# A Mamba-2 and mixture-of-experts layer on 8 cores: scan chunks of 64 tokens, a series on GpSimd, weight loads in pieces

**Trace summary.** How to read it: one execution, slowest core, us unless ns; L and a number is a source line. 1 busy time by engine, 2 the same in 40 slices (tenths; PEclk the granted TensorE clock), 3 DMA queues, 4 the chain that set the end, 5 groups by cost and what they waited for, 6 DMA issues and landing times.

```text
span 314.1 us, 6410 instructions; the slowest of 8 cores (311.3 to 314.1 us)
## 1 busy us (share of the span) xinstructions
PE 283.7 (90%) x2429; PEld 176.2 (56%) x2429; DVE 222.9 (71%) x462; ACT 205.5 (65%) x389; POOL 154.6 (49%) x176
## 2 busy tenths in 40 slices
PE   0788497879679999999999999999999999999995
PEld 0545494425244664554454444788776666466884
DVE  3648829888994443879679654788999598974453
ACT  1436755718999756889878754877896689970000
POOL 3425630056476535895198747656684620540300
PEclk9999859979999999999999999999999999998999
DMA  7997720000000000000101006962211110000001
GB/s 196 312 345 262 220 64 2 0 0 4 0 1 2 2 0 2 0 1 2 67 2 58 0 19 164 341 187 36 36 36 17 23 36 2 0 0 2 0 0 68
DMA packets 8254, 19.69 MB, mean 63 GB/s; under 512 B 1040, under 2 KB 5792, under 8 KB 7328
## 3 DMA queue, kind: packets, MB, share of 16 engines
q1 hardware_dynamic: 8224, 19.29, 20.8%
HBM read 18.23 MB, written 1.05 MB: 61 GB/s over the span
## 4 chain that ended last, share of the span: by engine, by line
PE 69%; DVE 20%; DMA 4%; issue 3%; SPq 1%; ACT 1%; DVEq 0%; POOL 0%; POOLq 0%; ACTq 0%
PE bank L649 13%; PE bank L650 13%; PE bank L651 13%; PE bank L1061 9%; DMA xbc<-w_x 4%; PE bank L922 3%; PE bank L687 2%; PE bank L747 2%; DVE xbc L1864 2%; PE bank L907 2%; PE bank L845 2%; PE bank L859 2%; PE bank L869 2%; PE bank L760 1%; DVE gu_l L1541 1%
## 5 line engine op out<-in xcount | busy, mean ns | idle before, releaser
L1061 PE MATMUL bank<-gu_l,xbc 128*128 128x256 f32 x128 | 28.6, 384 | 0.0
L649 PE MATMUL bank<-xh,gu_h 128*128 128x512 f16 (+1 forms) x68 | 26.6, 391 | 2.0 <-DVE arena L1650 2.0
L1061 PEld LDWEIGHTS bank<-gu_l,xbc 128*128 128x128 f32 x128 | 24.4, 192 | 4.4 <-issue 1.0
L650 PE MATMUL bank<-xl,gu_h 128*128 128x512 f16 (+1 forms) x68 | 26.5, 390 | 0.0
L651 PE MATMUL bank<-xh,gu_l 128*128 128x512 f16 (+1 forms) x68 | 26.3, 387 | 0.0
L1407 POOL TENSOR_TENSOR arena<-arena 128x512 f16<-128x512 f32 (+1 forms) x9 | 10.4, 1158 | 31.9 <-ACT arena L1179 31.9
L1402 POOL TENSOR_TENSOR arena<-arena 128x512 f32<-128x512 f32 x15 | 19.1, 1274 | 12.9 <-DVE arena L1650 11.6
L1895 DVE SCALAR_TENSOR_TENSOR wd_l<-bank,gv,wd_l 128x256 f32<-128x256 f32 x32 | 14.0, 479 | 14.1 <-PE bank L1061 13.3
L1121 ACT ACTIVATE late<-bank,late 128x512 f32<-128x512 f32 x23 | 17.9, 778 | 7.8 <-PE bank L651 5.4
L1648 DVE SCALAR_TENSOR_TENSOR late<-bank,late 128x509 f32<-128x509 f32 x23 | 17.0, 740 | 8.0 <-ACT arena L1122 7.8
L1864 DVE SCALAR_TENSOR_TENSOR xbc<-xbc,parm,bank 128x128 f32<-128x128 f32 x64 | 17.9, 341 | 6.6 <-PE bank L922 6.6
(11 more groups left out here) (285 smaller groups left out, 810.1 us busy)
## 6 DMA issues: line engine op xcount, KB each, us to landing
xbc<-w_x SPq DMA_DIRECT2D x4, 640.0 KB, 9.6
xbc<-w_down SPq DMA_DIRECT2D x1, 2176.0 KB, 9.8
arena<-c_rows SPq DMA_DIRECT2D x32, 64.0 KB, 2.7
gu_l<-w_out SPq DMA_DIRECT2D x1, 2048.0 KB, 11.7
gu_h<-w_z SPq DMA_DIRECT2D x1, 2048.0 KB, 17.5
xbc<-w_gu SPq DMA_DIRECT2D x1, 1152.0 KB, 22.5
arena<-x SPq DMA_DIRECT2D x2, 512.0 KB, 8.2
xbc<-w_gu SPq DMA_DIRECT2D x1, 1024.0 KB, 14.7
```

Source lines behind the costliest of these rows:

```text
L649: mm(o, wh, rh, start=start, stop=False)
L650: mm(o, wh, rl, start=False, stop=False)
L1061: last = mm(b[:, j * D:(j + 1) * D], xbc[:, n, span(2 * k + j)], wo[:, n, :], start=n == 2 * g, stop=n == 2 * g + 1)
```

**Timings so far.**

| | before |
|---|---|
| time, median of 3 | 317.6 us (317.39 to 318.14) |
| profiled execution | 315.91 us, span of its core 314.1 us |
| TensorE busy | 283.7 us (90%) |
| VectorE busy | 222.9 us (71%) |
| ScalarE busy | 205.5 us (65%) |
| GpSimd busy | 154.6 us (49%) |
| chain that ended last | TensorE 69%, VectorE 20%, DMA 4%, issue 3% |

**Task.**

```python
xn = layernorm(x)                                     # x: 4 x 1024 x 256
zxbcdt = (xn @ W_in + b_in) * mup_vector              # z 2048, x 2048, B 256, C 256, dt 32
xBC = silu(conv4(xBC) + conv_b)                       # causal, depthwise, 4 taps
dt = softplus(dt + dt_bias);  a = exp(dt * -exp(A_log))
state[t] = a[t] * state[t-1] + dt[t] * x[t] (outer) B[t]   # 32 heads x 64 x 32
y = state[t] . C[t] + D * x
y = groupnorm(y * silu(z)) * norm_w @ W_out + b_out   # 8 groups, rms
gu = xn @ W_gate_up                                   # shared expert 704, 8 experts of 176, top 2
ffn = sigmoid(xn @ W_sgate.T) * shared + sum_e combine_e * expert_e
out = x + y + ffn
```

**Modification.** The scan's matrices are built for 64 tokens: each chunk of 128 is handled as two halves that lie on the two halves of the partitions, with a state at the end of each. `diff`, `weigh` and `within` lose the block that joins the halves, and go by pairs of groups (16 items for 32). `states` and `new_states` run for seven halves where they ran for three chunks. C times B takes both halves of the partitions of one bank per chunk, in two banks in turn. The time-step series runs on GpSimd, in two instructions for each of VectorE's one. The low halves of two pieces of the experts' weights go to GpSimd. The weights of z and of the output are loaded in four pieces each, six of the eight before the scan. Three of the four `scale out` items stand in MAIN. Both lists have a new order. The decays of the core before are summed with half-chunk weights in `prev_tail`.

```diff
@@ MAIN, SCAN: new orders (cut)
-    ("hidden high", 0), ("dt", 1), ("spread", WDOWN), ("experts", 2), ("feed", 3), ("conv", 2), ("inner", 1),
+    ("split", (WGU, 2)), ("spread", WDOWN), ("experts", 2), ("dt", 1), ("conv", 2), ("hidden low", 0), ("dt", 2),
...
+            for i in range(2):
+                rows_of_z(i)
+                rows_of_out(i)
...
-            def c_times_b(q, b):
...
-                for r in range(4):
-                    c = mm(acc_bank[b][:, span(r)], xbc[:, NX + b, span(q)], cm[:, 4 * b + r, :], start=True, stop=True)
+            def c_times_b(q):
...
+                for b in range(2):
+                    pe.wait_ge(s_cm.sem, s_cm.at((q, b)))
+                    for e in range(2):
+                        half = slice(q * P + e * HALF, q * P + (e + 1) * HALF)
+                        c = mm(acc_bank[q % 2][HALF * e:HALF * (e + 1), b * 4 * HALF:(b + 1) * 4 * HALF], xbc[:, NX + b, half],
+                               cm[:, 4 * b:4 * b + 4, e * HALF:(e + 1) * HALF], start=True, stop=True, skip_group_check=True)
                 c.then_inc(s_g.sem, 1)
...
-                on_diagonal, above, below = [laid[:, r, k, :] for k in range(3)]
-                for e, w in enumerate([[on_diagonal, below], [above, on_diagonal]]):
-                    for to in range(2):
-                        last = mm(b[HALF * to:HALF * (to + 1), :, e, :], w[to], rows[:, :, e, :], start=True, stop=True,
-                                  skip_group_check=True)
+                for k in range(2):
+                    for e in range(2):
+                        last = mm(b[HALF * e:HALF * (e + 1), k, :, :], laid[:, 2 * gg % 4 + k, :], rows[:, :, e, :], start=True,
+                                  stop=True, skip_group_check=True)
...
             def states(q):
...
+                        for e in halves:
+                            rows = slice(HALF * e, HALF * (e + 1))
+                            last = mm(banks[e][S * h:S * (h + 1), g * HP:(g + 1) * HP], bp[rows, g, h, :], x[rows, w:w + HP],
+                                      start=True, stop=True, skip_group_check=True)
...
             def carried(s):
...
+                    for e in range(2):
+                        half = slice(k * P + e * HALF, k * P + (e + 1) * HALF)
+                        for h in (0, 2, 1, 3):
+                            rows = slice(S * h, S * (h + 1))
+                            o = HP * (h % 2)
+                            mm(banks[h // 2][o:o + HP, half], sc[(2 * q + e) % 5][rows, g + k, :],
+                               crep[rows, g + k, e * HALF:(e + 1) * HALF], start=False, stop=True, skip_group_check=True)
...
-                            last = mm(b[HP * e:HP * (e + 1), span(k)],
-                                      xd[:, (4 * (g + k) + h) * HP:(4 * (g + k) + h + 1) * HP],
-                                      mb[(s + k) % 4][:, span(h)], start=False, stop=True, skip_group_check=True)
+                    for o in range(2):
                         for e in range(2):
+                            rows = slice(HALF * e, HALF * (e + 1))
+                            pr = e ^ turn
+                            w = 4 * k + 2 * pr + o
+                            last = mm(banks[pr][HP * o:HP * (o + 1), k * P + e * HALF:k * P + (e + 1) * HALF],
+                                      xd[q % 2][g // 2][rows, w * HP:(w + 1) * HP],
+                                      mb[s // 2 % 2][rows, w * HALF:(w + 1) * HALF], start=turn + k == 0, stop=True,
+                                      skip_group_check=True)
...
                 if what == "pair":
+                    within(2 * p, 0)
                     carried(2 * p)
-                    within(2 * p)
+                    within(2 * p, 1)
...
-                for h in range(4):
-                    ins = fn(lb[s % 4][:, span(h)], b[:, span(h)], ACT.Exp, bias=da_own[:, q, 4 * g + h:4 * g + h + 1])
+                for w in range(8):
+                    part = slice(w * HALF, (w + 1) * HALF)
+                    ins = fn(lb[p % 2][:, part], b[:, part], ACT.Exp, bias=da_own[:, q, 8 * gg + w:8 * gg + w + 1])
...
+            def series_of_steps():
+
+                e, series = ex[:, :, 0:H], exi[:, :, 0:H]
+                done = 1
+                pool.wait_ge(s_square, 1)
+                gp.tensor_scalar(series, e, 1.0 / 15, None, ALU.mult).then_inc(s_series, 1)
+                for k in SERIES:
+                    pool.wait_ge(s_series, done)
+                    gp.tensor_scalar(series, series, 1.0 / k, None, ALU.add).then_inc(s_series, 1)
+                    pool.wait_ge(s_series, done + 1)
+                    gp.tensor_tensor(series, series, e, ALU.mult).then_inc(s_series, 1)
+                    done += 2
...
-                if part == 1:
-                    link(v.tensor_scalar(series, e, 1.0 / 15, None, ALU.mult))
-                    for k in (13, 11, 9, 7, 5, 3):
-                        link(v.scalar_tensor_tensor(series, series, 1.0 / k, e, ALU.add, ALU.mult))
+                    v.memset(carrier[:, :], 0.0).then_inc(s_square, 1)
                 if part == 2:
+                    dve.wait_ge(s_series, SERIES_OPS)
...
-                old, new = [sc[(q + k) % 2][:, :, :] for k in range(2)]
-                link(v.tensor_tensor(new, old, eb[:, :, P - 1:P].broadcast_to([P, G, HP]), ALU.mult))
-                b = taken(("st", q))
-                v.tensor_tensor(new, new, b[:, :].rearrange("p (g w) -> p g w", g=G),
-                                ALU.add).then_inc(d_done.sem, 1)
+                for e in range(2 - (q == Q - 1)):
+                    if q > 1 and e == 0:
+                        dve.wait_ge(d_full.sem, d_full.at(("y", G * (q - 2) + G - 1)))
+                    old, new = [sc[(2 * q + e + k) % 5][:, :, :] for k in range(2)]
+                    at_end = (e + 1) * HALF
+                    link(v.tensor_tensor(new, old, eb[:, :, at_end - 1:at_end].broadcast_to([P, G, HP]), ALU.mult))
+                    b = taken(("st", q, e))
+                    v.tensor_tensor(new, new, b[:, :].rearrange("p (g w) -> p g w", g=G), ALU.add).then_inc(d_done.sem, 1)
+                    dve.wait_ge(d_done.sem, d_done.at(("st", q, e)))
...
-                v.tensor_tensor(mb[s % 4].rearrange("p (h i) -> p h i", h=4),
-                                lb[s % 4].rearrange("p (h i) -> p h i", h=4),
-                                acc_bank[g // 4][:, span(k)].unsqueeze(1).broadcast_to([P, 4, P]),
-                                ALU.mult).then_inc(s_m.sem, 1)
+                v.tensor_tensor(mb[p % 2].rearrange("p (k h i) -> p k h i", k=2, h=4),
+                                lb[p % 2].rearrange("p (k h i) -> p k h i", k=2, h=4),
+                                acc_bank[q % 2][:, 2 * gg * HALF:(2 * gg + 2) * HALF].rearrange("p (k i) -> p k i", k=2)
+                                .unsqueeze(2).broadcast_to([P, 2, 4, HALF]), ALU.mult).then_inc(s_m.sem, 1)
```

More of the change, by code:

```diff
@@ L77 @@
 GU_BLOCKS = NF // PIECES[WGU]
+LAST_OF_PIECE = [GU_BLOCKS * (i + 1) - 1 for i in range(PIECES[WGU] - 1)] + [NF - 1]
 GU_COLS = [GU_BLOCKS * P] * (PIECES[WGU] - 1) + [FI - (PIECES[WGU] - 1) * GU_BLOCKS * P]
@@ L100 @@
 MAIN = [
[L101 to L105, removed]
@@ L111 @@
[L111 to L115, removed]
@@ L116 @@
[L116 to L135, removed]
+    ("high", (WX, 1)), ("high", (WX, 2)), ("add", 0), ("norms", WX), ("own stats", 0), ("low", (WX, 1)), ("conv", 0),
@@ new lines @@
+    ("feed", 0), ("gram part", 0), ("high", (WX, 3)), ("feed", 1), ("silu", 0), ("gram part", 1), ("gram part", 2),
+    ("own norm", 0), ("low", (WX, 2)), ("conv", 1), ("gram", WGU), ("low", (WX, 3)), ("norms", WGU), ("tokens", 1),
+    ("small", 0), ("turn", 0), ("small", 1), ("take small", 0), ("silu", 1), ("turn", 1), ("spread", WGU), ("exp", 0),
+    ("scale", WGU), ("high", (WGU, 0)), ("route", 0), ("gram", WDOWN), ("add", 1), ("route", 1), ("low", (WGU, 0)),
+    ("dt", 0), ("route", 2), ("experts", 0), ("largest", WGU), ("norms", WDOWN), ("hidden high", 0), ("feed", 2),
@@ new lines @@
+    ("split", (WGU, 1)), ("tokens low", 1), ("experts", 1), ("feed", 3), ("tail", 0), ("inner", 0),
+    ("split", (WGU, 2)), ("spread", WDOWN), ("experts", 2), ("dt", 1), ("conv", 2), ("hidden low", 0), ("dt", 2),
+    ("inner", 1), ("split low", (WGU, 1)), ("feed", 4), ("take tail", 0), ("tail decay", 0), ("conv", 3), ("add", 2),
+    ("largest", WDOWN), ("split low", (WGU, 2)), ("split", (WDOWN, 0)), ("experts", 3), ("scale", WDOWN),
+    ("hidden high", 1), ("inner", 2), ("conv", 4), ("feed", 5), ("hidden high", 2), ("split", (WDOWN, 1)),
@@ new lines @@
+    ("two banks", 0), ("add", 3), ("split low", (WDOWN, 0)), ("silu", 2), ("hidden low", 1), ("weigh b", 0),
+    ("add", 4), ("experts", 4), ("inner", 3), ("down", 0), ("states", 1), ("down", 1), ("hidden high", 3),
+    ("hidden low", 2), ("turn", 2), ("add", 5), ("conv", 5), ("split", (WDOWN, 2)), ("inner", 4), ("down", 2),
```

(110 more changed lines are left out.)

128 lines of the change are left out of this document (59 added, 69 removed).

**Forecast.** The prediction took the scan, about 184 to 266 us, to be bound by TensorE, VectorE and ScalarE together. It summed 317.6 - 9 (scan) - 2.5 (series off VectorE's chain) = 306 us, range 298 to 313.

**Effect.** Run time went up by 2.2%.

The change made the kernel slower. It took 323.8 us (median of 5 runs, 323.59 to 326.59) against 317.39 us; the ratio is 1.0219, 95% interval 1.0166 to 1.0273. The profiled execution took 323.59 us, its slowest core 321.8 us.

The account below looks back on a forecast made before the run.

Parts of the forecast that it names:

- It lasts longer on GpSimd but beside other work: Before the scan: the time-step series leaves VectorE's chain, where six steps took 2.5 us, and runs longer on GpSimd.
- the sum's 2.5 us for the first part: Before the scan: 2.5 us taken off because the time-step series leaves VectorE's chain.
- the 2 us more that the prediction gives to the new order of the middle: Before the scan: a gain of 2 us more from the new order of the middle.
- The strongest way to the other side: Longer GpSimd series and new order hold TensorE up 8 us early; doubled state chain eats scan's gain: 320 us; slower 0.08.
- Chunks of 64 halve the within products, 8 us less: TensorE in the scan: half the columns in the within-chunk products, sixteen pairs saving about 0.5 us each, 8 us.
- The other terms of TensorE: Scan: exponent sums 3.5 us and C times B 4.4 us less; four state products and fourth B turn 2 to 3 more.
- VectorE 9 us less: Scan: sixteen weighings (11 us) and three scalings (5 us) go; four state updates (1.4 us each) and a weighted B (1.2) come.
- the 7 us of the forecast: ScalarE in the scan: 128 exponentials at half the columns, from 387 to perhaps 330 ns each, 7 us less.
- The least relieved engine sets the gain, so 9 us: Scan: the least relieved of three engines sets the gain, states follow one another twice as often; 9 us taken.
- Three scalings in the middle have room: VectorE: three scalings (5 us) move from the scan to the middle, where it has room.

**Why the prediction was wrong.**

The prediction was 306 us (298 to 313) with a chance of 0.89 for faster; the kernel took 323.8 us. Two steps failed. GpSimd's new work was put down as lasting longer but beside other work, with nothing for what it does to VectorE: that made the kernel slower than before. And the scan was to give 9 us and gave none on the mean of the cores: without the collision the kernel is still not faster.

The main cause of the measured outcome is a collision of GpSimd and VectorE at 64 us on some of the cores. GpSimd's 4.08 us subtraction for a low half of the experts' weights, which the change gives to it, starts just ahead of VectorE's last time-step instructions; one of these then takes 4.04 or 4.17 us instead of 0.29 or 0.43, TensorE waits 6.1 to 6.4 us for it and its granted clock is 1.2 GHz until 81 or 82 us. Those cores, two of eight in the profiled run, come 8 us late to the scan. With one wait that lets the time steps finish first, the kernel took 1.0086 times the time of before, not 1.0219, and the median core 313.2 us, the same as before the change. With the series moved back to VectorE, which put the collision on all eight cores of the profiled run, the median core took 319.8 us and the kernel 326.5.

The Trainium skill, page "SBUF — State Buffer", section "🔬 SBUF: two separate sides", says that VectorE and GpSimd share a pair of ports as an exclusive lock: whoever starts first has it for the whole instruction, and the other is fully blocked. It names VectorE's two-port modes and its instructions with two SBUF inputs as those concerned. This case agrees: an instruction with two SBUF inputs took 4.17 to 4.19 us instead of 0.43 and a tensor-scalar 4.04 instead of 0.29, and each ended within 0.3 us of GpSimd's. That the tensor-scalar ran in a two-port mode isn't written in the trace; it takes 0.29 us for 256 columns where the one with two inputs takes 0.43. VectorE's instructions that read one operand from a PSUM bank keep their time beside the same subtraction: on core 0 one of the experts' took 0.75 us at 66.52 us, with GpSimd's running from 65.90 to 69.97.

Point by point:

- "It lasts longer on GpSimd but beside other work": the series took 11.5 us there against about 3 us, 0.86 and 0.74 us an instruction. On the five cores with neither the collision nor a late first expert block TensorE's sums for the state before (`prev_tail`) still begin at 66 to 67 us, where it was 73 to 76, and the last expert block at 186 to 187 against 187 to 190. That is 1.7 us on the mean, so the sum's 2.5 us for the first part is nearly right for these cores; the 2 us more that the prediction gives to the new order of the middle are missing from its sum. The strongest way to the other side was put as TensorE held up early by 8 us, by the length of the series; the 8 us came, but from the lock and only on some cores. The step that failed is that GpSimd's new work was costed by its own time and not by what it does to VectorE's: 0.29 us became 4.04, and TensorE waited 6.4 us.
- "Chunks of 64 halve the within products, 8 us less": this term was mis-sized. In the scan of one core they took 17.5 us before and 15.0 after. Each product has half the columns, but there are twice as many, each with half the rows: 512 instructions for 256. One took 64 ns before and takes 24 to 29 ns now, so per pair 1.02 us became 0.8 to 0.9.
- The other terms of TensorE held: exponent sums 10.5 to 6.4 us (forecast 3.5 less), C times B 9.1 to 4.5 (forecast 4.4 less), states 3.3 to 5.8 (forecast 2 to 3 more), what the state brings in 10.7 to 11.1. In sum 8.3 us less, not 13.
- "VectorE 9 us less": it fell by 3 us, from 72.6 to 69.6 in the scan's stretch. The weighings went from 21.3 to 10.9 us, but the state updates took 12.3 us, not 4.1 plus 5.6: some of their instructions last 1.9 us instead of 0.69, and GpSimd is busy beside them. ScalarE fell from 71.4 to 64.1 us, the 7 us of the forecast.
- "The least relieved engine sets the gain, so 9 us": the main wrong term of the sum. By the prediction's own figures the least relieved engine was ScalarE with 7 us; by the measured ones it was VectorE with 3. The gain was 1.8 us on cores with a full clock and none on the mean (90.5 to 90.9 us). From 194 to 222 us the chain of waits runs through ScalarE, GpSimd and VectorE; TensorE, with less to do, idles there, on core 4 for 4 us of 35, where it had idled for 0.7. On five of the eight cores its clock then drops to 1.2 GHz for 3 to 10 us, which no core of the profiled kernel before did in its scan. Stretches with 3.4 us at the low clock took 91.2 us, with 6.8 us 92.4, with 10 us 93.0, against 88.5 to 88.8 with none. With the collision removed, leaving out three eighths of the within products changed the time by nothing, and the summed time at the low clock rose from 24 to 54 us.
- "Three scalings in the middle have room": with the old first part and these scalings in it, the last expert block began 3.8 us later, of which about 2 us arose at the first scaling and the rest ahead of it, from a cause that stays open. In the new order the undisturbed cores show no such loss.

What is shown and what isn't: the collision accounts for 1.3% of the 2.2%, by removing it. The last 0.9% is open. In the traces it goes with two things: time at the low clock in the scan, and single cores that come 4 to 6 us late to their first expert block. Those had a granted clock of 1.2 GHz from 33 us to 47 us or later, and in all three profiled kernels that have the wait the slowest core is one of them. Neither was removed by a run: issuing large products twice (3.8 us more in the scan's stretch, 3.4 us in the kernel before) didn't hold the clock up. The page "TensorE: Matmul & The Clock Gate" of the Trainium skill, section "HAM oscillation — how this bites in real kernels", describes a kernel whose waits between short bursts of matmuls, there for DMA, throttle the clock again. In the scan this case agrees in part: between 210 and 220 us TensorE was idle for 4.1 and 3.6 us on two cores whose clock then fell, and for 3.5 us on one that kept 2.4 GHz.

**What to carry to other kernels.**

When work goes to GpSimd, look at which VectorE instructions can fall beside it: one with only SBUF operands may wait for the whole of GpSimd's instruction, so let a long one start behind the short chain that TensorE waits for. Cost a split into smaller products by the time of one times their new number, not by their area. And look at the spans of all cores: when a metric takes the slowest of eight, a wait that hits two of them is the result, and a lighter TensorE that idles may lose in clock what it saved in work (seen here core by core, not tested).

**What the runs showed of the hardware that wasn't expected.**

- A 0.29 us VectorE instruction took 4.04 us beside a 4.08 us one of GpSimd. Start times 3 us apart decided it.
- After 6.4 us without a matmul TensorE was granted 1.2 GHz until 82.4 us, though it was busy again from 70.6 us.
- Whether a core was hit at 64 us went with its clock shortly before: the two cores hit had the full clock from 53 us on, the six others 3 to 7 us at 1.2 GHz between 53 and 62 us. Less clock there went with an earlier start of the scan.
- Sixteen 64x64 by 64x64 fp32 instructions took 0.39 to 0.46 us, sixteen of 128x64 by 128x128 took 1.02; thirty-two of 32x64 by 32x64 took 0.62, the same as sixteen of 32x64 by 32x128 before (0.60).
- Less work for TensorE in the scan came with more time at the low clock (24 us to 54 us, summed over cores), and so did more work in the wrong place (24 to 48).
